# Mixture-of-experts blocks of 128 rows instead of 256 in an attention and expert layer

## What was changed

RB becomes 128 and RT becomes 1. There are 39 blocks and 4992 slots in place of 23 and 5888. Everything that is sized by RB follows. Both layers' weights are still loaded once per block. Three views are cut to the part of their tile that is used.

```diff
-RB = 256
+RB = 128
 RT = RB // P
 GBUFS = 4
...
-        rows_g = keys[:, 0, :].bitcast(F32).rearrange("p (b r e) -> p b r e", b=GBUFS, r=RT)
-        xgT = v_unit[:, 0, :, :].rearrange("p k c -> p (k c)").rearrange("p (b k r) -> p b k r", b=2, k=KH)
+        rows_g = keys[:, 0, :].bitcast(F32)[:, 0:GBUFS * RT * E].rearrange("p (b r e) -> p b r e", b=GBUFS, r=RT)
+        xgT = v_unit[:, 0, :, :].rearrange("p k c -> p (k c)")[:, 0:2 * KH * RB].rearrange("p (b k r) -> p b k r", b=2, k=KH)
...
-                nc.vector.tensor_copy(xgT[:, t, :, :].rearrange("p k r -> p (k r)"), st[:, 0, :]).then_inc(xgT_copied, 1)
+                nc.vector.tensor_copy(xgT[:, t, :, :].rearrange("p k r -> p (k r)"), st[:, 0, 0:KH * RB]).then_inc(xgT_copied, 1)
...
-                nc.vector.tensor_tensor(y_sb[:, t, :, :], st[:, 1 + t, :].rearrange("p (r e) -> p r e", r=RT),
+                nc.vector.tensor_tensor(y_sb[:, t, :, :], st[:, 1 + t, 0:RT * E].rearrange("p (r e) -> p r e", r=RT),
                                         b2_sb[:, t, :].unsqueeze(1).to_broadcast([P, RT, E]), ALU.add).then_inc(y_biased, 1)
```

## What the kernel has to compute

```python
def _L0_ffn_ref(x, wr, br, w1, b1, w2, b2):
    scores = jnp.einsum('bsh,he->bse', x, wr) + br
    expert_id = jnp.argmax(scores, axis=-1)
    h = jnp.einsum('bsh,ehf->ebsf', x, w1) + b1[:, None, None, :]
    h = jax.nn.gelu(h, approximate=False)
    y = jnp.einsum('ebsf,efh->ebsh', h, w2) + b2[:, None, None, :]
    one_hot = jax.nn.one_hot(expert_id, E, dtype=x.dtype)
    return jnp.einsum('ebsh,bse->bsh', y, one_hot)
x = L0_attn_x
xn = _layernorm(x, axis=-1)
x = x + _L0_attn_ref(xn, ...) + _L0_ffn_ref(xn, ...)
```

## The kernel as it stood

| | |
|---|---|
| time, median of 3 | 2957.8 us (2953.08 to 2962.84) |
| profiled execution's own time | 2957.92 us |
| its span | 2956.1 us |
| PE, DVE, ACT, POOL busy | 97%, 85%, 81%, 37% |
| expert stage (hidden of block 0 to the end) | 2618.7 to 2956.1 us |
| DMA moved in 2740 to 2800 us | 218 GB/s |
| blocks, slots | 23, 5888 |

### Profiler output for the unedited kernel

One profiled execution on the slowest core, in us unless ns is written; L12 is line 12 of the kernel. 1 busy time (PEld: TensorE's weight loads), 2 busy tenths in 40 slices (PEclk: granted clock), 3 DMA queues, 4 the chain that ended last, 5 costly groups with the idle time before them and its releaser, 6 DMA issues.

```text
span 2956.1 us, 102026 instructions
## 1 busy us (share of the span) xinstructions
PE 2855.2 (97%) x26610; PEld 1132.3 (38%) x26610; DVE 2511.7 (85%) x2472; ACT 2384.3 (81%) x4562; POOL 1102.1 (37%) x2872
## 2 busy tenths in 40 slices
PE   6989999999999999999999999999999999899998
PEld 3423333333333333333333333333333333288887
DVE  6689999999999999999999999999999999321111
ACT  5469999999999999999999999999999999712221
POOL 1114444444444444444333333333333333334443
PEclk9979999999999999999999999999999999999999
DMA  7413333333332323333322322222223233265564
GB/s 226 119 34 65 64 64 64 63 63 63 63 63 61 61 62 61 64 64 64 64 64 63 63 63 63 64 61 61 61 62 64 64 64 64 72 232 201 204 208 144
DMA packets 315806, 250.84 MB, mean 85 GB/s; under 512 B 250097, under 2 KB 291319, under 8 KB 297591
## 3 DMA queue, kind: packets, MB, share of 16 engines
q1 hardware_dynamic: 308122, 234.10, 32.8%
q0 software_dynamic: 7648, 16.29, 1.8%
HBM read 186.77 MB, written 31.24 MB: 74 GB/s over the span
## 4 chain that ended last, share of the span: by engine, by line
PE 93%; DVE 3%; issue 2%; DMA 1%; ACT 0%; SPq 0%; POOL 0%; ACTq 0%; POOLq 0%; DVEq 0%
PE pv L556 38%; PE st L529 37%; PE ring L645 5%; PE st L656 5%; PE ring L538 3%; PE ring L498 2%; DVE chunk_max L853 2%; PE ring L621 1%; PE st L470 0%; DVE stats L793 0%; DMA b_sb<-b 0%; PE st L634 0%; DMA wide<-o_rows 0%; ACT big L733 0%; PE ring L481 0%
## 5 line engine op out<-in xcount | busy, mean ns | idle before, releaser
L853 DVE TENSOR_REDUCE chunk_max<-ring 128x1 f32<-128x1024 f32 x2048 | 2377.6, 1218 | 44.5 <-PE ring L538 28.3
L733 ACT ACTIVATE big<-st 128x512 f32<-128x512 f32 x4096 | 2184.2, 599 | 194.6 <-PE st L529 123.2
L556 PE MATMUL pv<-big,v_unit 128*32 128x256 f32 x16384 | 1286.6, 391 | 31.9 <-ACT pv_sb L726 31.6
L529 PE MATMUL st<-queries,keys 51*128 51x512 f16 x4096 | 1269.6, 382 | 12.4 <-issue 10.9
L538 PE MATMUL ring<-keys,queries 48*128 48x512 f16 x4096 | 1267.9, 383 | 5.8 <-DVE chunk_max L853 5.7
L529 PEld LDWEIGHTS st<-queries,keys 51*128 51x128 f16 x4096 | 333.4, 93 | 994.8 <-issue 886.5
L556 PEld LDWEIGHTS pv<-big,v_unit 128*32 128x32 f32 x16384 | 339.9, 108 | 618.7 <-issue 607.3
L1033 POOL TENSOR_TENSOR o_pairs<-o_in 128x256 f32<-128x256 f32 x128 | 93.4, 730 | 782.0 <-DMA o_in<-pv_sb 782.0
L538 PEld LDWEIGHTS ring<-keys,queries 48*128 48x128 f16 x4096 | 341.6, 93 | 67.3 <-issue 57.9
L753 ACT ACTIVATE big<-ring,b_sb 128x256 f32<-128x256 f32 x184 | 77.1, 471 | 241.8 <-PE ring L645 241.7
L990 POOL TENSOR_TENSOR v_unit<-v_all,bvr_sb 128x512 f32 (+1 forms) x128 | 162.6, 1270 | 49.4 <-issue 33.5
(11 more groups left out here) (102 smaller groups left out, 957.5 us busy)
## 6 DMA issues: line engine op xcount, KB each, us to landing
keys<-k_parts SPq DMA_DIRECT2D x256, 256.0 KB
v_all<-w SPq DMA_DIRECT2D x46, 1024.0 KB, 6.7
keys<-k_parts SPq DMA_DIRECT2D x256, 128.0 KB
o_in<-pv_sb SPq DMA_DIRECT2D x1024, 32.0 KB
queries<-max_parts SPq DMA_DIRECT2D x384, 1.0 KB
x_sb<-x SPq DMA_DIRECT2D x4, 1024.0 KB, 9.5
xn_rows<-wide SPq DMA_DIRECT2D x4, 1024.0 KB, 4.5
q_parts<-wide SPq DMA_DIRECT2D x16, 256.0 KB, 2.7
```

Of the source, the lines that this page charges most:

```text
L529: nc.tensor.matmul(st[:, j % STBUFS, :], keys[LOW:LOW_END, t, j * P:(j + 1) * P], queries[LOW:LOW_END, t, :], start=True, stop=True).then_ ...
L556: last = nc.tensor.matmul(pv[c:c + VCOL, lo:hi], v_unit[:, t, j, :], probs[:, j % PBUFS, lo:hi], start=(j < 4 and lo == 0), stop=(j >= KT ...
L733: nc.scalar.activation(probs[:, j % PBUFS, :], st[:, j % STBUFS, :], ACT.Exp, scale=0.25).then_inc(st_taken, 1)
L853: nc.vector.tensor_reduce(chunk_max[:, t, c // NKC, c % NKC:c % NKC + 1], ring[:, c % 2, :, :].rearrange("p a b -> p (a b)"), axis=X_AXIS, ...
```

## Timing with the edit

Run time went up by 2.2%.

With blocks of 128 rows the kernel took 3020.5 us (3013.9 to 3028.3, 4 runs) against 2956.5 us before (4 runs): a ratio of 1.0215, with a 95% interval of 1.0192 to 1.0238. It is slower by about 64 us. The forecast was 2970 us with a range up to 3005.

A forecast was written before the change was run, and what follows sets the result against it. Weight-buffer turn-round was the bound: 19 turns of 17.4 us and a last block make 338 us, 10 more; first gather adds 3, tail returns 2, routing takes 1: 12 us more, 2970 us, range 2952 to 3005.

The forecast's parts named there:

- TensorE needs 7.2 us for a block of 128 rows: Expert stage: hidden layer 3.5 us, output 3.46, transposes 0.2; 281 us for 39 blocks, taken alone 47 us less.
- the feared spacing of 0.19 us: Hidden layer's matmuls of 128 columns: a float32 weight load needing its full 0.19 us would make the time about 3020 us.
- A load of a block's weights lands 8.0 us after its first issue: Expert stage's weight loads: from first issue to last piece landed, 9.2 us before, about 8.0 with fewer gathered bytes in between.
- 7.2 + 2.2 + 8.0 = 17.4 us for two blocks: Expert stage, turn-round of a weight buffer: computing, delay to first issue, load; 8.7 us a block, TensorE idle 1.5 in each.
- the slow side: Case for a slower kernel: float32 weight loads taking their full 0.19 us, time about 3020 us.
- The two smaller terms: Start and end of the expert stage: first load put off some 3 us more, shorter tail giving back 2.
- the first gather of the sums: Start of the expert stage: issued only 5 us in, it puts off the first weight load by some 3 us more.

## Review

### Why the prediction was wrong

**The main cause of the outcome** was forecast: with 128 rows a block is computed faster than its successor's weights can be fetched after it, as two buffers allow a load only when the block two before has ended. TensorE idled 76 us before the hidden layers where it had waited 0.9. With the weight loads cut to an eighth of their bytes, which leaves most weights unloaded, the expert stage of the same kernel took 304.7 us, against 400.4 with full loads and 337.4 before the change, and the kernel 2915.9 us. With all bytes loaded, but layer 1's weights asked for when the hidden layer ends instead of the block, it took 2963.0 us, against 3020.5. The direction, slower, was right; the size was 12 us forecast and 64 measured, outside the range.

**TensorE needs 7.2 us for a block of 128 rows**: nearly. At full clock the hidden layer takes 3.6 us, the transposes 0.22 and the output 3.47, 7.3 us in all. The matmuls of 128 columns are 0.11 us apart, as inferred from the transposes and from the matmuls of one column, and the feared spacing of 0.19 us did not come, though a weight load has that duration in the profile. The Trainium skill, page "TensorE: Matmul & The Clock Gate", section "LDWEIGHTS (loading the stationary operand)", puts a weight load of 128 columns at 128/1.2 = 107 ns. The matmuls of one column, 0.107 us apart, agree with it. The spacing at 128 columns is near it too, but it does not single the weight load out: half of the 0.216 us at 256 columns is 0.108.

**A load of a block's weights lands 8.0 us after its first issue** (9.2 before, less for fewer gathered bytes): this term was mis-sized. It measured 9.3 us. No row had given a price for the gathers, and fewer of them gave nothing back. One reason may be that the other buffer's load was now issued 2 us before this one had landed (at 2716.07 and 2718.07 us in the pair of blocks read); no run separates that. With an eighth of the weights, a load still needs 2.1 us to be issued and 3.3 us for its last piece to land, so much of the term does not shrink with bytes. Where TensorE did not wait for the biases, which are issued last, its idle time was 0.7 us shorter for two blocks. Over the 18 pairs of blocks the error of 1.3 us is 23 us. The Trainium skill, page "DMA: Bandwidth & Descriptors", section "Anatomy of one DMA — SWDGE (gpsimd) path", fits a transfer there as about 2.0 us plus its bytes at 436 GB/s; a constant part beside the bytes agrees with the run of an eighth, though these loads are issued by SyncE.

**The sum "7.2 + 2.2 + 8.0 = 17.4 us for two blocks"** (one block on TensorE, from its end to the first issue, the load): this is the step that failed most. Two blocks measured 20.4 us. The sum used for the block behind the wait the same duration as for one without a wait. TensorE was idle for some 4 us ahead of it, and its hidden layer then took 5.46 us; one at full clock behind a wait took 3.81 in the same execution, 1.65 less. In the one read most finely the granted clock was 1.00 (2.4 GHz) for about the first microsecond, 0.50 (1.2 GHz) for the next 3.3 us and 1.00 again at its end. All 18 even blocks behind a wait had such a hidden layer (5.4 us or more): 18 x 1.65 = 30 us, the largest part of the missing time. With matmuls of no use put into the wait, every hidden layer took 3.7 to 3.9 us and the time fell to 2997.9 us, although the DMA engines were nearly as busy beside them (busy for a share of 0.90 against 0.97 to 0.99 in the stretches read). The Trainium skill, page "TensorE: Matmul & The Clock Gate", section "What's actually happening", says that the throttled state is the default and activity releases it; the clock's return within each slow hidden layer agrees with that.

**The range**: the slow side was thought of only as a slower weight load, worth 50 us, with a time of about 3020 us. That this is the measured time is chance: it came by two other ways, 30 us of clock and 23 us of load, and some 2 us of the 7.3 us block. The two smaller terms take back 3 of them: the first gather of the sums put off the first load by about 1.5 us instead of 3 (block 2 began 20.2 us into the stage, where a turn without it gives 7.3 + 2.1 + 9.3 = 18.7), and from TensorE's end to the end of the span it took 5.5 us, 3.8 less than the 9.3 before, where 2 less was forecast.

### What to carry to other kernels

When a block is made smaller and its weights are loaded anew each time, compare the time of two blocks with the whole round of a buffer: end of use, issue, landing, use. Issue and landing did not shrink with the block here: a load took 9.2 us with 256 rows and 9.3 with 128. If the round is the longer, TensorE can be paid for twice: for the wait, and for a slower clock behind it, so a wait of 4 us cost nearly 6. The first remedy to look at is to release each part of a buffer at its own last use; it moved no byte less and returned 57 of 64 us. Even so the kernel with 128 rows was then no faster than the one with 256 (2963.0 us against 2958.5 on the same chip).

### What the runs showed of the hardware that was not expected

The length of the wait alone did not tell whether the clock fell. In the kernel after, a wait of 2.84 us was followed by a hidden layer of 3.81 us, and one of 2.66 us by one of 5.47 us:

```profile
2677.00 5.47 PE L645 MATMUL ring<-v_unit,v_all 128*128 128x128 f32 x32 [2.66 <-DMA b_sb<-b]
...
3003.82 3.81 PE L645 MATMUL ring<-v_unit,v_all 128*128 128x128 f32 x32 [2.84 <-issue]
```

With the biases on a semaphore of their own it showed more plainly: behind waits of 3.56, 3.60 and 3.63 us the hidden layer took 3.83 to 3.84 us, and behind one of 2.04 us it took 5.46.

In the slow hidden layers read finely the clock did not fall in the wait but behind it, after up to 1 us of matmuls, and it came back before the layer ended. Another engine's rows bear the granted clock out. ScalarE's pairs of GELUs follow the matmuls. In a slow hidden layer that began at 2718.07 us the first pair came 1.27 us after its start, as in the fast one above (1.25). The next two came 1.71 and 1.64 us apart, and the last 0.89 us, the spacing of a fast one.

```profile
2719.34 0.62 ACT L753 ACTIVATE big<-ring,b_sb 128x128 f32<-128x128 f32 x2 [8.46 <-PE ring L645]
2721.05 0.63 ACT L753 ACTIVATE big<-ring,b_sb 128x128 f32<-128x128 f32 x2 [1.08 <-PE ring L645]
2722.69 0.63 ACT L753 ACTIVATE big<-ring,b_sb 128x128 f32<-128x128 f32 x2 [1.01 <-PE ring L645]
2723.58 0.63 ACT L753 ACTIVATE big<-ring,b_sb 128x128 f32<-128x128 f32 x2 [0.27 <-PE ring L645]
```
